# A graph-attention kernel on one core: chunk-wise first stage, bound checks on two of five gathers, and a shorter copy and transpose of the weighted sums

### What does this kernel compute?

```python
x_in = layernorm(x)                        # 6250 nodes x 256, float32
q, k, v = x_in @ Wq.T + bq, x_in @ Wk.T + bk, x_in @ Wv.T + bv    # 8 heads of 32
e = edge_attr @ We.T                       # 206250 edges x 64, sorted by dst
alpha = sum(q[dst] * (k[src] + e), -1) / sqrt(32)
alpha = segment_softmax(alpha, dst)
out = segment_sum((v[src] + e) * alpha, dst)
x_r = x_in @ Wskip.T + bskip
beta = sigmoid([out, x_r, out - x_r] @ Wbeta.T)
h = beta * x_r + (1 - beta) * out
y = layernorm(x_in + h, ln1); y = layernorm(y + gelu(y @ W1.T + b1) @ W2.T + b2, ln2)
x = x + y
out = x + shared_mlp(layernorm(x)) + top2_of_4_experts(layernorm(x))
```

### What does the change do?

The first stage takes statistics, inverse root (now a power on GpSimd, with the -0.5 exponent in `half1`) and normalisation per chunk, loads chunk by chunk with the weights between the first two, and counts edge boundaries between chunks. Tiles for indices and edges move to the outer scope, so that the first stage loads the first groups' indices and edges and joins the indices. Three of the five gathers read the loaded indices as they are, without a bound; two keep the bound, and the join fills only their two columns, in three small instructions in place of two larger ones and a copy behind a wait. Only those two tiles of each gather buffer are cleared, all on VectorE. The copy of pZ keeps, of each 32 rows, only the 128 columns that are used, in five copies in place of one, and one transpose takes the place of two matrix products.

```diff
+            CUT_TILES = (KB - 1, T - 1)
+            def join_indices(dve, j, first, value):
+                dve.wait_ge(idx_landed[j], value)
+                for rows, n, col, o in ((slice(0, HP), 0, KB - 1, 0), (slice(HP, P), 0, KB, 1), (slice(0, P), 1, 2 * KB - 1, 1)):
+                    dve.scalar_tensor_tensor(out=srcg[j][rows, n:n + 1], in0=posb[rows, col:col + 1], scalar=lenb[rows, first(o)],
+                                             in1=srci[j][rows, col:col + 1], op0=ALU.subtract, op1=ALU.max).then_inc(idx_ready, 1)
...
+                        def root(i):
+                            m = slice(i * W7, (i + 1) * W7)
+                            pool.wait_ge(stats_done, i + 1)
+                            pool.tensor_tensor(rstd[:, m], var[:, m], half1[:, :], ALU.pow).then_inc(rstd_done, 1)
...
-                        act.wait_ge(stats_done, 1)
-                        act.activation(lnv[:, :], var[:, :], ACT.Ln, bias=epsc[:, 0:1]).then_inc(rstd_done, 1)
-                        act.wait_ge(rstd_done, 1)
-                        act.activation(rstd[:, :], lnv[:, :], ACT.Exp, scale=-0.5).then_inc(rstd_done, 1)
...
+                        look(0)
+                        moments(0)
+                        look(1)
                         normalize(0)
...
+                            if i == N7 - 1:
+                                dve.wait_ge(sel_ready, 1)
+                                for j in range(AHEAD - 1):
+                                    join_indices(dve, j, lambda o: slice(2 * j + o, 2 * j + o + 1), IDX)
                             rows_out(i)
...
+                                if t in CUT_TILES:
+                                    n = CUT_TILES.index(t)
+                                    pool.indirect_dma_start(
+                                        out=F[s][:, t, 0:KV], out_offset=None, in_=kv_d,
+                                        in_offset=bass.IndirectOffsetOnAxis(ap=srcg[s][:, n:n + 1], axis=0),
+                                        bounds_check=NP - 1, oob_is_err=False,
+                                    ).then_inc(gathered[s], 16)
+                                else:
+                                    col = t if t < KB else t + 1
+                                    pool.indirect_dma_start(
+                                        out=F[s][:, t, 0:KV], out_offset=None, in_=kv_d,
+                                        in_offset=bass.IndirectOffsetOnAxis(ap=srci[s][:, col:col + 1], axis=0),
+                                    ).then_inc(gathered[s], 16)
...
-                        for s in range(SLOTS, GB):
-                            pool.memset(F[s][:, :, 0:KV], 0.0).then_inc(blank, 1)
-                        pool.wait_ge(blank, 15)
...
+                                dve.memset(F[s][:, KB - 1:T:T - KB, 0:KV], 0.0).then_inc(rows_blank, 1)
...
+                        def z_rows(value):
+                            act.wait_ge(slot_free, value)
+                            for r in range(0, P, C):
+                                c = r // C % KD
+                                act.activation(Zs[r:r + C, 0:P], pZ[r:r + C, c * P:(c + 1) * P], ACT.Copy).then_inc(z_out, 1)
+                            act.activation(Zs[:, P:ZH], pZ[:, D:ZW], ACT.Copy).then_inc(z_out, 1)
...
-                                    act.wait_ge(slot_free, it * GB + (GB + j + 1))
-                                    act.activation(Zs[:, :], pZ[:, 0:ZW], ACT.Copy).then_inc(z_out, 1)
+                                    z_rows(it * GB + (GB + j + 1))
...
-                            for c in range(KD):
-                                pe.matmul(pZv[:, g].rearrange("p (o c r) -> p o c r", o=2, c=KD)[:, :, c, :], Zs[:, c * P:(c + 1) * P],
-                                          ident[:, :].rearrange("p (o c r) -> p o c r", o=2, c=KD)[:, :, c, :], start=True, stop=True)
-                            pe.transpose(pZe[0:DE, g], Zs[:, D:ZW], ident[:, :]).then_inc(zt_filled, 1)
+                            pe.transpose(pZv[:, g], Zs[:, 0:P], ident[:, :])
+                            pe.transpose(pZe[0:DE, g], Zs[:, P:ZH], ident[:, :]).then_inc(zt_filled, 1)
```

More of the change, by code:

```diff
@@ L147, in build, with load_indices, load_edges, starts @@
             sel_ready = sem("sel_ready")
+            F3 = [sbt(mid, f"F3{i}", [P, CH]) for i in range(SLOTS)]
+            srci = [sbt(mid, f"srci{i}", [P, 2 * KB], I32) for i in range(GB)]
+            CUT_TILES = (KB - 1, T - 1)
+            srcg = [sbt(mid, f"srcg{i}", [P, len(CUT_TILES)], I32) for i in range(GB)]
+            idx_landed = [sem(f"idx_landed{i}") for i in range(GB)]
+            f3_landed = [sem(f"f3_landed{i}") for i in range(SLOTS)]
+            idx_ready, offs_ready = sem("idx_ready"), sem("offs_ready")
+            IDX, F3N, AHEAD, GA = 32, 64, 8, 6
+            def load_indices(sp, oa, ob, j):
+                s, done = srci[j % GB], idx_landed[j % GB]
+                sp.dma_start(s[:, 0:KB], src_d[HP:][bass.ds(oa, KB * P)].rearrange("(t p) -> p t", p=P)).then_inc(done, 16)
+                sp.dma_start(s[:, KB:2 * KB], src_d[bass.ds(ob, KB * P)].rearrange("(t p) -> p t", p=P)).then_inc(done, 16)
+            def load_edges(sp, oa, ob, j):
+                s = j % SLOTS
+                for o, at in enumerate((oa, ob)):
+                    cols = slice(o * OW, (o + 1) * OW)
+                    sp.dma_start(F3[s][DE:K3, cols].bitcast(I32), a["dst"][bass.ds(at, OW)].partition_broadcast(GN)
+                                 ).then_inc(f3_landed[s], 16)
+                    sp.dma_start(F3[s][0:DE, cols], a["edge_attrT"][:, bass.ds(at, OW)]).then_inc(f3_landed[s], 16)
+            def starts(first, n):
+                _, at = nc.values_load_multi_w_load_instructions(
+                    offs[0:1, bass.ds(first, n)], engines=[mybir.EngineType.SP], min_val=0, max_val=E,
+                    skip_runtime_bounds_check_because="clamped to E by the vector engine")
+                return at
+            def join_indices(dve, j, first, value):
[3 more added lines that the diff above has]
+                                             in1=srci[j][rows, col:col + 1], op0=ALU.subtract, op1=ALU.max).then_inc(idx_ready, 1)
             with ExitStack() as s1:
@@ L201, in build @@
                 WKT = 2
+                I_COUNT, I_BOUNDS, I_INDEX = min(1, N7 - 1), min(2, N7 - 1), min(4, N7 - 1)
+                assert N7 >= 6
                 with nc.Block() as block:
@@ L205, in _, with load_x @@
                     def _(sp):
-                        sp.dma_start(firsts[:, :], a["dst_first"].partition_broadcast(P)).then_inc(first_landed, 16)
-                        for i in range(N7):
+                        def load_x(i):
                             sp.dma_start(U[:, i * W7:(i + 1) * W7, 0:D], x_d[:, i * W7:(i + 1) * W7, :]).then_inc(x_landed[i], 16)
+                        load_x(0)
                         sp.dma_start(bk_d.rearrange("(d o) -> d o", o=1), a["W3"][:, DE:DE + 1]).then_inc(bk_stored, 16)
@@ L214, in _ @@
                         sp.dma_start(Wkv[:, :, D:KV], wv).then_inc(wv_landed, 16)
+                        if N7 > 1:
+                            load_x(1)
                         sp.dma_start(bkv[:, D:KV], a["bv"].partition_broadcast(P)).then_inc(bias_landed, 16)
-                        sp.dma_start(src_d[HP:], a["src"]).then_inc(src_stored, 16)
-                        sp.dma_start(src_d[0:HP], a["src"][0:HP]).then_inc(src_stored, 16)
+                        sp.dma_start(firsts[:, :], a["dst_first"].partition_broadcast(P)).then_inc(first_landed, 16)
+                        for i in range(2, N7):
+                            load_x(i)
                         sp.wait_ge(bk_stored, 16)
@@ L241, in _ @@
                                 sp.dma_start(q_v[:, :, NP:NP + P], qs[0][:, :, 0:P]).then_inc(q_stored[0], 16)
-                            sp.wait_ge(kv_emptied, (i + 1) * W7)
-                            sp.dma_start(kv_v[:, i * W7:(i + 1) * W7, :], kvs[i % 2][:, :, :]).then_inc(kv_stored[i % 2], 16)
+                            for m0, m1 in ((0, W7),) if i + 1 < N7 or W7 == 1 else ((0, W7 - 2), (W7 - 2, W7)):
+                                sp.wait_ge(kv_emptied, i * W7 + m1)
+                                sp.dma_start(kv_v[:, i * W7 + m0:i * W7 + m1, :], kvs[i % 2][:, m0:m1, :]).then_inc(kv_stored[i % 2], 16)
                             if i + 2 < N7:
                                 store_xn(i + 2)
+                            if i == I_BOUNDS:
+                                sp.wait_ge(start_ready, 1)
+                                sp.dma_start(bound_d.rearrange("(c p) -> p c", p=P), starti[:, :]).then_inc(bounds_stored, 16)
+                                sp.wait_ge(bounds_stored, 16)
+                                sp.dma_start(srow[:, :], bound_d.rearrange("(a n) -> a n", a=1)).then_inc(bounds_landed, 16)
```

(103 more changed lines are left out.)

73 lines of the change are left out of this document (20 added, 53 removed).

### What did one profiled run look like?

One profiled execution on the slowest core, in us unless ns is written; L12 is line 12 of the kernel. 1 busy time (PEld: TensorE's weight loads), 2 busy tenths in 40 slices (PEclk: granted clock), 3 DMA queues, 4 the chain that ended last, 5 costly groups with the idle time before them and its releaser, 6 DMA issues. The chain is left out here.

```text
span 4896.8 us, 77796 instructions
## 1 busy us (share of the span) xinstructions
PE 3987.9 (81%) x22945; PEld 2314.9 (47%) x22945; DVE 1982.6 (40%) x5598; ACT 1467.4 (30%) x3451; POOL 2084.2 (43%) x2150
## 2 busy tenths in 40 slices
PE   6578778887878878888887888777887876999999
PEld 3244444444444444444444444444444444555556
DVE  5333333333333333333333333333333336677775
ACT  2123333333323323333323333323332322333332
POOL 3345555555555555555555555554555540000000
PEclk9778888888888888888888888888888877999999
DMA  6445555555555555555555555555555522000000
GB/s 196 152 126 139 133 131 136 137 142 135 132 140 131 134 138 136 137 139 137 137 135 137 135 136 137 140 134 130 139 137 141 132 52 70 21 26 26 24 18 17
DMA packets 646091, 572.83 MB, mean 117 GB/s; under 512 B 433799, under 2 KB 533873, under 8 KB 646016
## 3 DMA queue, kind: packets, MB, share of 16 engines
q0 software_dynamic: 159424, 423.18, 30.5%
q1 hardware_dynamic: 486608, 148.92, 15.0%
HBM read 638.65 MB, written 33.05 MB: 137 GB/s over the span
## 5 line engine op out<-in xcount | busy, mean ns | idle before, releaser
L612 POOL DMA_INDIRECT F<-kv_rows,srcg x1990 | 1995.7, 1003 | 1821.9 <-DVE srcg L673 1264.9
L870 PE MATMUL ring<-ident,F 128*128 128x128 f32 x3954 | 756.4, 312 | 460.7 <-ACT FT L798 230.8
L897 PE MATMUL pZ<-F,PT 128*64 128x320 f32 x4704 | 977.0, 518 | 31.3 <-issue 30.2
L870 PEld LDWEIGHTS ring<-ident,F 128*128 128x128 f32 x3954 | 498.2, 157 | 764.5 <-issue 463.3
L798 ACT ACTIVATE FT<-ring 128x512 f32<-128x512 f32 (+1 forms) x1186 | 585.3, 523 | 585.7 <-remote 296.4
L689 DVE TENSOR_REDUCE nmx<-pS 128x1 f32<-128x384 f32 x394 | 219.8, 558 | 1147.5 <-remote 959.0
L695 DVE COPY PT<-pPT 128x384 f32<-128x384 f32 x393 | 219.0, 557 | 1110.1 <-remote 621.2
L804 ACT ACTIVATE Pw<-pS,nMn 128x384 f32<-128x384 f32 x394 | 229.0, 581 | 1267.3 <-DVE nMn L690 1078.6
L897 PEld LDWEIGHTS pZ<-F,PT 128*64 128x64 f32 x4704 | 427.6, 159 | 376.0 <-issue 228.2
L903 PE MATMUL pM<-ident,F 64*128 64x64 f32 x1965 | 236.0, 242 | 185.8 <-issue 129.3
L903 PEld LDWEIGHTS pM<-ident,F 64*128 64x128 f32 x1965 | 170.7, 146 | 419.6 <-issue 419.4
(11 more groups left out here) (212 smaller groups left out, 4056.0 us busy)
## 6 DMA issues: line engine op xcount, KB each, us to landing
F<-in_edge_attrT SPq DMA_DIRECT2D x792, 80.0 KB
F<-kv_rows,srcg POOLq DMA_INDIRECT x1990
F<-in_dst SPq DMA_DIRECT2D x792, 20.0 KB
srci<-src_front SPq DMA_DIRECT2D x800, 1.5 KB
kv_rows<-kvs SPq DMA_DIRECT2D x7, 1792.0 KB, 6.7
qb<-q_cols SPq DMA_DIRECT2D x100, 64.0 KB
U<-in_x SPq DMA_DIRECT2D x7, 896.0 KB, 10.9
xn_rows<-xs SPq DMA_DIRECT2D x7, 896.0 KB, 6.7
```

The costliest lines, as they stand in the source:

```text
L612: pool.indirect_dma_start(out=F[s][:, t, 0:KV], out_offset=None, in_=kv_d, in_offset=bass.IndirectOffsetOnAxis(ap=srcg[j % GB][:, col:col ...
L870: m = pe.transpose(ring[n % 2][:, k * w + (t - t0) * P:k * w + (t - t0 + 1) * P], F[j][:, t, k * P:(k + 1) * P], ident[:, :])
L897: m = pe.matmul(pZ[rows, 0:ZW], PT[:, t, rows], F[s][:, o * TO + t, D:FP], start=(t == 0), stop=(t == KB - 1))
```

### How fast was the old version?

| what | before |
|---|---|
| time, median of 3 runs | 4900.99 us (4856.96 to 4906.78) |
| profiled execution: time / span | 4898.53 us / 4896.8 us |
| mean granted TensorE clock | 0.86 of full speed |
| busy share PE / DVE / ACT / POOL | 81% / 40% / 30% / 43% |
| first gathers issued | 209 us |
| HBM traffic over the span | 137 GB/s |

### Did it help?

The edit cost 0.99% of the run time.

The changed kernel takes 4936.58 us (median of 11 runs, 4914.79 to 4946.93) where the kernel before takes 4890.51 us beside it: a ratio of 1.0099, 95% interval 1.0074 to 1.0125. It is slower by 1%. The profiled execution has a span of 4934.2 us against 4896.8 us, 37.4 us more, and the two traces divide that as follows.

A forecast was written before the change was run, and what follows sets the result against it. The prediction took the second stage as most of the kernel, with TensorE nearest its limit (busy 403 of 500 us). It summed 4901 - 20 - 13 - 100 = 4768 us and predicted 4765 us, range 4620 to 4870.

The forecast's parts named there:

- the loop's saving of 100 us: Second stage: one transpose replacing two products saves TensorE 0.43 us per group, 170 us over 392 groups; 60% counted, 100 us.
- nothing counted for the gathers: Second stage: gathers issue in about the same time with or without a bound, 1 us, not the average limit; 0 us.
- hidden: Second stage: five copies add 1.0 us of ScalarE per group, mostly off the path as ScalarE is busy only a third.
- The first stage, 20 us: Kernel start: first normalised rows, at 42.9 us before, need only one chunk seen; half of that estimated, 20 us saved.
- the seam, 13 us: From 192.3 us to the first gather at 209.1: two half-size clears before that gather save 13 of 16.8 us.
- The side named as unlikely: Second stage: longer copies delay the ring transposes wait for; 1.0 us per group, 390 us, about 5160 us; slower: 0.07.

### Why was the prediction wrong?

**The main cause.** The loss comes from taking the bound off three of five gathers together with the shorter join of their indices: with all five gathers joined and bounded again, and everything else of the change in place, the kernel took 4871 us, ratio 0.9971 (0.9945 to 0.9996), against 4937 us, ratio 1.0099, with the change. That is 65 us; of the 54 us between the two profiled executions, 49 lie between first and last gather (3813.9 and 3862.7 us). It turns a small gain into the loss of 46 us. With the copies and products of the sums put back instead, it stayed at 4939 us. The granted clock does not follow the times: from 400 to 3900 us it was 0.84 before, 0.83 with the change, and 0.82 in the faster kernel with five bounds.

This loss does not explain the whole miss. Without it, at 4871 us, the kernel was 0.3% faster than before, where 2.8% had been forecast (4901 to 4765 us), and still just above the range of 4620 to 4870 us: the loop's saving of 100 us, the largest term of the sum, did not come either.

**The first step that failed: nothing counted for the gathers.** The prediction said that the gathers issue in about the same time with a bound or without, are not the limit on average, and counted nothing for them. The issue itself did change little (949 ns against 1003), and GpSimd is busy only half of the time, but the conclusion from the average was wrong. Writing only the bound back over the loaded indices took 4916 us, so about 20 of the 65 us seem to go with the flag and the start-to-start spacing of 1.25 us without it in place of 1.30 us (the intervals of the two kernels overlap a little). It is not the extra rows: under five joined and bounded columns, 398, 423, 431 and 522 MB of rows took 4867, 4871, 4872 and 4872 us. It is not the index tile that the gathers read: with three of them reading the loaded tile, under five bounds, the ratio was 0.9982. By elimination the other 45 us go with the shape of the join (its instructions, its columns, the size of its tile); that part alone was not tried, and why a shorter join should cost time stays open.

**What was seen of the mechanism.** The second stage runs in a cycle: some groups at full pace, then a place where TensorE's signals arrive up to 11 us late, all at once, after two groups' gathers have been issued without a pause (in the changed kernel some 2 us after the last). The table counts, from the profiled execution of each kernel, the places where the maximum of the scores starts over 7 us late, how often the next such place comes three or four groups on, and the mean time of a group:

```
                                      late over 7 us   3 apart   4 apart   us per group
before                                      95            41        32         9.60
change                                      95            11        74         9.72
change, old copies and products             96            13        66         9.77
change, one copy                            97            15        71         9.68
bound flag again, indices as loaded         59            16         7         9.72
five bounds                                 81            22        13         9.60
```

The three kernels with gathers without the flag lock to one late signal in every four groups, mostly at the same two places of each block of eight; none of the others locks to four. That ties the locking to the flag or the spacing. It does not explain the whole loss: with the flag written again the kernel is not locked, has the fewest late signals of the six, and is as slow per group as the change in its profiled execution, one of its slower ones; with five bounds and three gathers on the loaded tile there were fewer still, 48, and the kernel was not slow. Why these signals come late at all is open.

**The second step that failed: TensorE's saving of 100 us in the loop.** Predicted: 0.43 us per group saved by one transpose in place of two products, 60% of it kept, and the longer copies on ScalarE mostly hidden. The rows showed 0.31 us saved (the lone transpose takes 0.31 us, not 0.19) and 0.85 us more on ScalarE per group. Nothing was left of the term: the changed kernel took 4939 us with the old copy and products and 4937 us with the new ones, and the new ones alone, put into the kernel before, made it 0.56% slower (4915 us). With one narrower copy in place of the five, the short transpose was worth 38 us (4939 to 4901); the five copies took 35 us back (4901 to 4937), as TensorE's waits for copied keys rose from 167.2 to 203.0 us in 2000. The rest never came: with the work gone, TensorE only waited longer for those keys (98.0 to 167.2 us). And "hidden" was wrong: ScalarE is idle two thirds of the time, but these copies stand in front of the copy of the next keys.

**The first stage, 20 us, and the seam, 13 us.** The prediction saved 20 us by an earlier start of the products and 13 us between their end and the first gather. The mechanism was right at both ends: the first normalised rows came 22.4 us earlier, and the seam shrank by 11 us. But statistics, counting and roots now stand between the products of the first chunks. TensorE waited 10.53 us in one place for VectorE's copy of a product, where VectorE had first to normalise, take statistics and count, and its granted clock was 0.89 from 60 to 120 us where it was 1.00. The stage ended 4.8 us later than before, so the gathers began 6.3 us earlier and not 33. The end of the kernel after the last gather took 10.3 us less, which was not foreseen; why is not shown.

**The side named as unlikely.** The way to a slower kernel that the prediction named, the longer copies delaying the ring of transposes at 390 us, exists at a tenth of its price, 35 us, and is not what made the kernel slower: it only took back the saving.

### What carries over to other kernels?

An engine busy half of the time can still matter to the rhythm of a loop: before counting nothing for a change to when its transfers start, look at how they fall in runs, and at what the other engines do during a run. Shortening the work of the busiest engine pays only as far as what replaces it is off the chain; here a third of a microsecond off TensorE was paid back by copies on an engine with two thirds idle. When several edits come together, put back each alone: the part whose price looked plainest (fewer checks, fewer instructions) was the one that cost.

### What did the runs show of the hardware that was not expected?

- TensorE's semaphores came up to 11.5 us after the recorded end of the matmul, then in a burst (five within 0.33 us), in the changed kernel some 2 us after the last of ten gathers issued without a pause; every kernel's trace has delays of about 10 us. The semaphores of VectorE and ScalarE came after 0.01 us. A step that waits on a matmul can be idle for that long with no recorded instruction to blame.
- The gathered volume did not matter to this loop: with all five gathers bounded, 397.61 to 522.25 MB on the gathers' queue took 4867 to 4872 us.
- The bound check costs GpSimd about 50 ns per gather of 128 rows (949 ns without, 1003 with).
- Of TensorE's clock: it was still granted at its upper level of 2.4 GHz when the late signals began and TensorE's starts fell from about 6 to 2.4 matmuls per us; it fell to 1.2 GHz some 4 us later and stayed there for 3 to 14 us.
